# Gated delta attention, RWKV mixing and routed FFN in one kernel: other orders of work on ACT and DVE, and the out-projection by three fp32r terms with no state update in a head's last chunk

**Trace summary.** The page is one execution under the profiler, slowest core; times in us unless marked ns, Lnnn a source line. Parts: engine busy times, 40 slices in busy tenths (PEclk is TensorE's granted clock), DMA queues, the critical chain, the costliest instruction groups (busy, mean ns, idle before and its releaser), DMA issues. The chain is left out here.

```text
span 3697.6 us, 75469 instructions
## 1 busy us (share of the span) xinstructions
PE 3171.6 (86%) x27888; PEld 2381.9 (64%) x27888; DVE 2802.7 (76%) x6451; ACT 1711.3 (46%) x5514; POOL 903.5 (24%) x1345
## 2 busy tenths in 40 slices
PE   1899999889999989989999989898989898428789
PEld 0777777777777777767777767676767776313344
DVE  4677777777777777777777777777777777599985
ACT  3445545454555554545455555455545554222221
POOL 0112222112222222222122212122222221365541
PEclk6899999999999999999999999999999998668999
DMA  5332322222323232322232323232223321200000
GB/s 221 95 91 81 91 81 88 80 86 75 94 79 94 69 96 65 91 83 90 82 91 82 90 77 90 77 94 79 90 84 89 83 82 24 74 12 17 23 9 17
DMA packets 398221, 288.44 MB, mean 78 GB/s; under 512 B 230016, under 2 KB 361216, under 8 KB 379904
## 3 DMA queue, kind: packets, MB, share of 16 engines
q1 hardware_dynamic: 397856, 283.62, 25.5%
HBM read 232.84 MB, written 50.73 MB: 77 GB/s over the span
## 5 line engine op out<-in xcount | busy, mean ns | idle before, releaser
L928 DVE SCALAR_TENSOR_TENSOR conv<-xb,convw,conv 128x512 f32<-128x512 f32 x768 | 570.7, 750 | 69.6 <-ACT conv L654 51.3
L473 PE MATMUL bank<-wout,onT 128*128 128x512 f32 x1024 | 533.5, 646 | 17.0 <-issue 17.0
L494 PE MATMUL bank<-w_hi,x_hi 128*128 128x256 f32 x1024 | 323.2, 316 | 151.4 <-ACT conv L654 151.4
L485 PE MATMUL bank<-x_hi,w_hi 128*128 128x512 f32 x1024 | 431.5, 421 | 18.1 <-DVE w_lo L934 14.9
L985 POOL TENSOR_TENSOR small<-small,half 128x4 f32<-128x4 f32 x64 | 64.7, 1011 | 1496.9 <-DVE small L761 1496.9
L485 PE MATMUL bank<-x_hi,w_lo 128*128 128x512 f32 x1024 | 401.2, 392 | 0.0
L485 PE MATMUL bank<-x_lo,w_hi 128*128 128x512 f32 x1024 | 400.8, 391 | 0.0
L995 POOL TENSOR_SCALAR De<-Dl,small 128x128 f32<-128x128 f32 x512 | 356.5, 714 | 118.1 <-ACT Dl L607 118.1
L650 ACT ACTIVATE xb<-bank 128x512 f32<-128x512 f32 x256 | 151.1, 590 | 406.5 <-PE bank L485 218.9
L494 PEld LDWEIGHTS bank<-w_hi,x_hi 128*128 128x128 f32 x1024 | 216.3, 211 | 180.4 <-ACT conv L654 177.7
L918 DVE TENSOR_TENSOR acc<-bank,acc 128x512 f32<-128x512 f32 x256 | 172.3, 689 | 183.2 <-PE bank L473 181.2
(11 more groups left out here) (205 smaller groups left out, 7116.4 us busy)
## 6 DMA issues: line engine op xcount, KB each, us to landing
x_hi<-x_hi_scratch SPq DMA_DIRECT2D x64, 1024.0 KB, 5.0
x_lo<-x_lo_scratch SPq DMA_DIRECT2D x64, 1024.0 KB, 8.1
decay<-decay_scratch SPq DMA_DIRECT2D x64, 512.0 KB, 5.5
M_scratch<-M SPq DMA_DIRECT2D x128, 256.0 KB, 2.3
w_raw<-in_w_proj SPq DMA_DIRECT2D x64, 384.0 KB, 5.5
Tc<-T_scratch SPq DMA_DIRECT2D x64, 128.0 KB, 2.4
wout<-in_w_out SPq DMA_DIRECT2D x16, 512.0 KB, 3.2
xT<-in_x_chunks SPq DMA_DIRECT2D x1, 4096.0 KB, 12.7
```

The lines of the kernel that those rows point to most:

```text
L473: mm = pe.matmul(banks[4 + b][:], lhsT=onT[:, j, b, :], rhs=t["wout"][:, j, :], start=j == 0, stop=j == 1)
L485: mm = pe.matmul(banks[j % 2][:].rearrange("p (b t) -> p b t", b=B), lhsT=t[f"w_{p}"][:, k, j, :], rhs=t[f"x_{q}"][:, k], start=i == 0, st ...
L494: mm = pe.matmul(banks[half][:, i * 256:(i + 1) * 256], lhsT=t[f"x_{p}"][:, k, b, :], rhs=t[f"w_{q}"][:, k, 4:6, :], start=n == 0, stop=n ...
L928: dve.scalar_tensor_tensor(out=y3, in0=xb[:, :, i:i + C], scalar=t["convw"][:, j, i:i + 1], in1=y3, op0=ALU.mult, op1=ALU.add).then_inc(on ...
```

**Old kernel.**

| | us |
|---|---|
| three runs | 3694.45, 3695.97, 3705.48; median 3695.97 |
| profiled execution, its time | 3699.39 |
| its span, first to last instruction | 3697.6 |
| PE busy (share of the span) | 3171.6 (86%) |
| DVE busy | 2802.7 (76%) |
| ACT busy | 1711.3 (46%) |
| POOL busy | 903.5 (24%) |
| mean granted clock of TensorE | 0.938 |

**Computes.**

```python
mixed = silu(causal_conv(x @ w_qkv, taps=4)); q, k, v = split(mixed)   # z = x @ w_z
q, k = l2norm(q) * DK ** -0.5, l2norm(k)
def step(Sm, inp):                       # a scan over 512 tokens
    q_, k_, v_, g_, b_ = inp
    Sm = Sm * exp(g_)
    delta = (v_ - k_ @ Sm) * b_
    Sm = Sm + outer(k_, delta)
    return Sm, q_ @ Sm
og = o * silu(z)
on = og * rsqrt(mean(og * og) + EPS) * norm_w
x = layernorm(x + on.reshape(B, S, 4096) @ w_out)
```

**Change tried.**

- w_out comes from memory half by half (512 columns of one value head) into `wout_raw`, the second half issued behind the load of Tc; in each head's first stage ACT copies it to `wout_hi` (fp32r) and POOL subtracts to `wout_lo`. ACT's `turn` writes `onT_hi` in fp32r and a new DVE `turn` writes `onT_lo` = bank * norm_w - onT_hi. `out` makes 6 fp32r matmuls of 512 columns instead of 2 fp32 ones, and waits for onT_lo and wout_lo.
- In a head's last chunk (`grows(s)` false) the copy of K, De, PE's `update` and the state's update are left out: nothing reads that state.
- ACT: `project(r+2, 2)` goes ahead of `lengths(r)`, `project(r+2, 3)` and `gate(r+2, 0)` right behind it; `silu(r+2, 1)` and `(r+2, 2)` go behind `normed(r)`, `silu(r+2, 3)` behind `join_a`; of the weights' `split`s only the first stays ahead of `join_a`, the third and fourth go behind `join_b`.
- DVE: `decays` is made one stage earlier, behind the second `out` (in place, in E, whose DMA now waits for P); `factors` goes ahead of `taps(r+2, 1)`, `taps(r+2, 3)` behind the first `out`; the new `turn` stands between the first and the second half of the solve; the weights' `split(r+3, 0)` goes behind the solve, `split(r+3, 2)` behind all `out`s.
- The squares of k and q are written over their own bank, not to an SBUF tile.
- Counters of semaphores follow (`grown`, `scaled`). Order of calls on PE is as before.

```diff
+OUT_TERMS = [(j, a, b) for j in range(HJ) for a, b in PAIRS]
+    grows = lambda s: s % NC < NC - 1
+    grown = lambda s: 3 * (s // NC) + min(s % NC, 3)
 # sync
+        def fetch_wout(h, j):
+            if h + j:
+                sp.wait_ge(on["wout_lo"], HJ * h + j)
+            sp.dma_start(t["wout_raw"][:], a["w_out"][h, :, j]).then_inc(on["d_wout"], 16)
...
             if 0 <= i and i % NC == 0:
-                sp.dma_start(t["wout"][:], a["w_out"][i // NC]).then_inc(on["d_wout"], 16)
+                fetch_wout(i // NC, 0)
...
+            if 0 <= i and i % NC == 0:
+                fetch_wout(i // NC, 1)
...
-                    sp.wait_ge(on["E"], 2 * p)
-                sp.dma_start(t["decay"][:]...
+                    sp.wait_ge(on["P"], 2 * p)
+                sp.dma_start(t["E"][:]...
 # tensor
         def update(s):
+            if not grows(s):
+                return
...
         def out(s, b):
...
-            pe.wait_ge(on["onT"], 2 * s + 2)
-            pe.wait_ge(on["d_wout"], 16 * (s // NC + 1))
-            for j in range(HJ):
-                mm = pe.matmul(banks[4 + b][:], lhsT=onT[:, j, b, :], rhs=t["wout"][:, j, :], start=j == 0, stop=j == 1)
+            pe.wait_ge(on["onT_lo"], 2 * s + 2)
+            pe.wait_ge(on["wout_lo"], HJ * (s // NC + 1))
+            for i, (j, p, q) in enumerate(OUT_TERMS):
+                mm = pe.matmul(banks[4 + b][:], lhsT=t[f"onT_{p}"][:, j, b, :], rhs=t[f"wout_{q}"][:, j, :], start=i == 0,
+                               stop=i == len(OUT_TERMS) - 1)
 # scalar, lengths_kq
-                    op = act.activation(t["junk"][:, n], bank[:, b * C:(b + 1) * C], ACT.Square, accum_out=t["sums"][:, n:n + 1])
+                    op = act.activation(row, row, ACT.Square, accum_out=t["sums"][:, n:n + 1])
 # scalar, loop
             if state:
                 update(r)
+                if r % NC == 0:
+                    split_wout(r // NC, 0)
             if ahead:
                 silu(r + 2, 0)
+                project(r + 2, 2)
             if state:
                 lengths(r)
             if ahead:
-                project(r + 2, 2)
+                project(r + 2, 3)
+                gate(r + 2, 0)
+            if state:
+                normed(r)
+                if r % NC == 0:
+                    split_wout(r // NC, 1)
+            if ahead:
                 silu(r + 2, 1)
-                project(r + 2, 3)
                 silu(r + 2, 2)
-            if state:
-                normed(r)
-            if ahead:
-                gate(r + 2, 0)
-                silu(r + 2, 3)
             if state:
                 turn(r)
...
                 join_a(r + 1)
+            if ahead:
+                silu(r + 2, 3)
             if fresh:
                 split(r + 3, 1)
-                split(r + 3, 2)
             if solve:
                 join_b(r + 1)
             if fresh:
+                split(r + 3, 2)
                 split(r + 3, 3)
 # vector
+        def turn(s):
+            for j in range(HJ):
+                hi_j, lo_j = (t[name][:, j].rearrange("p b s -> p (b s)") for name in ("onT_hi", "onT_lo"))
+                dve.wait_ge(on["onT_hi"], 2 * s + j + 1)
...
+                dve.scalar_tensor_tensor(out=lo_j, in0=banks[6 + j][:], scalar=t["normw"][:], in1=hi_j.bitcast(F32), op0=ALU.mult,
+                                         op1=ALU.subtract).then_inc(on["onT_lo"], 1)
 # vector, loop
-            if solve:
-                decays(r + 1)
...
                 output(r)
                 update(r)
+                factors(r)
             if ahead:
                 taps(r + 2, 1)
-            if state:
-                factors(r)
-            if ahead:
                 taps(r + 2, 2)
-                taps(r + 2, 3)
             if solve:
                 x_part(r + 1, 0)
+                y_part(r + 1, 0)
+            if state:
+                turn(r)
+            if solve:
+                x_part(r + 1, 1)
+                y_part(r + 1, 1)
             if fresh:
                 split(r + 3, 0)
-            if solve:
-                y_part(r + 1, 0)
-                x_part(r + 1, 1)
-                y_part(r + 1, 1)
             if state:
                 out(r, 0)
+            if ahead:
+                taps(r + 2, 3)
             if fresh:
                 split(r + 3, 1)
             if state:
                 out(r, 1)
-            if fresh:
-                split(r + 3, 2)
+            if ahead:
+                decays(r + 2)
             if state:
                 out(r, 2)
                 out(r, 3)
             if fresh:
+                split(r + 3, 2)
                 split(r + 3, 3)
 # gpsimd
+        def split_wout(h, j):
...
+            pool.wait_ge(on["wout_hi"], HJ * h + j + 1)
+            pool.tensor_tensor(t["wout_lo"][:, j], t["wout_raw"][:], t["wout_hi"][:, j], ALU.subtract).then_inc(on["wout_lo"], 1)
...
             if state:
+                if r % NC == 0:
+                    split_wout(r // NC, 0)
                 factors(r)
+                if r % NC == 0:
+                    split_wout(r // NC, 1)
```

More of the change, by code:

```diff
@@ L30 @@
 OLD = -1e38
-TERMS = [(k, a, b) for k in range(KT) for a, b in (("hi", "hi"), ("hi", "lo"), ("lo", "hi"))]
-SETUP_SEMS = "d_first d_in d_scratch x_split ones zeroed cleared ab yrow exs w_plus ln gates cums others ends betas tokens tok_copied".split()
+PAIRS = (("hi", "hi"), ("hi", "lo"), ("lo", "hi"))
+TERMS = [(k, a, b) for k in range(KT) for a, b in PAIRS]
+OUT_TERMS = [(j, a, b) for j in range(HJ) for a, b in PAIRS]
+SETUP_SEMS = "d_first d_in d_scratch x_split ones zeroed ab yrow exs w_plus ln gates cums others ends betas tokens tok_copied".split()
 ATTENTION_SEMS = """d_x d_w0 d_w1 d_conv d_decay d_ends d_wout d_M d_N d_T d_Tc
@@ L39 @@
     E last kq_turned K_read squares n2 r2 nk cum cf ncum wq gram M P v_turned Vn
-    base Tc Uc X Xc Y T64 U_diag Y4_read XF xf UF U_done
-    KS R QS O_state TR Dl De PD O_sum og SD S_first S_next ss f ron on on_turned onT out_proj acc""".split()
+    base Tc Uc X Xc Y T64 Y4_read XF xf UF U_done
+    KS R QS O_state TR Dl De PD O_sum og SD S_first S_next ss f ron on on_turned onT_hi onT_lo wout_hi wout_lo out_proj acc""".split()
 TAIL_SEMS = """d_wkv d_ffn d_ctx0 d_ctx1 d_ctx2 d_ctx3 d_out0 d_out1 fills
@@ L71, in decoder_kernel @@
         with ExitStack() as attn:
-            for name, *shape in (("level", Q), ("tok", B, NC, 2 * HV), ("normw", 1), ("convw", 4, TAPS), ("wout", HJ, D),
+            for name, *shape in (("level", Q), ("tok", B, NC, 2 * HV), ("normw", 1), ("convw", 4, TAPS), ("wout_raw", D),
                                  ("U0", 8, 128), ("U1", 8, 128)):
@@ L96, in decoder_kernel @@
                                  ("Tc", 8, Q), ("Uc", 8, Q), ("Xc", 8, Q), ("xf", 8, 64), ("S", B, HJ, DH), ("R", B, HJ, DH),
-                                 ("Dl", B, HJ, DH), ("De", B, HJ, DH), ("O", B, HJ, DH), ("onT", HJ, B, C),
+                                 ("Dl", B, HJ, DH), ("De", B, HJ, DH), ("O", B, HJ, DH),
                                  ("ss", 8), ("f", 8), ("ron", 8)):
                 sb(attn, name, 128, *shape)
-            for name, *shape in (("x_hi", KT, B, C), ("x_lo", KT, B, C), ("w_hi", KT, 6, 128), ("w_lo", KT, 6, 128)):
+            for name, *shape in (("x_hi", KT, B, C), ("x_lo", KT, B, C), ("w_hi", KT, 6, 128), ("w_lo", KT, 6, 128),
+                                 ("wout_hi", HJ, D), ("wout_lo", HJ, D), ("onT_hi", HJ, B, C), ("onT_lo", HJ, B, C)):
                 sb(attn, name, 128, *shape, dtype=F32R)
@@ L889, in update @@
         def update(s):
[L890 removed]
+            if s % NC == 0 or not grows(s):
                 return
             for half in range(2):
[L893 removed]
+                dve.wait_ge(on["SD"], 2 * grown(s) + half + 1)
                 dve.wait_ge(on["QS"], 2 * (later(s) + 1))
```

66 lines of the change are left out of this document (39 added, 27 removed).

**Estimate beforehand.** PE bounds the kernel, but a DVE chain decides when ACT serves it. Stages sum to 178.4 us a head against 190.3; 11.9 less over 15.5 heads is 184 us, giving 3512 us, range 3425 to 3610 for 8 in 10.

**Outcome.** The kernel now needs 5.1% less time.

The changed kernel takes 3513.3 us (median of 4 runs, 3510.1 to 3517.0), the kernel before beside it 3700.7 (4 runs). The ratio is 0.949, with an interval of 0.946 to 0.952. The profiled execution spans 3508.0 us where that of before spans 3697.6, and TensorE's mean granted clock is 0.958 (0.938 before). The forecast was 3512.

A forecast was written before the change was run, and what follows sets the result against it.

The forecast's parts named there:

- The walk: One stage followed through DVE, ACT and PE: types 0 to 3 take 42.1, 43.7, 48.9, 43.7 us, 178.4 a head.
- P: Time in a stage when `y_part`, behind the first `out` in the solve's second half, ends: 37.05 us, 35.45 in type 0.
- Rival (b): DVE's chain is longer than walked: each stage loses 1.5 us more, 5.9 a head, 3605 us; chance 0.22.
- ACT's order: Projection evictions around `lengths`: `gate` starts at once; the L494 wait and the clock loss behind it go.
- `split(0)`: Type 1's solve: DVE's split waits 4.13 us for ACT; moved behind the solve, the stage takes 43.7 instead of 50.9.
- Type 2 pays: Late weight splits at type 1's end make type 2's M 5.2 us late: stage 48.9, now 49.2.
- Rival (a): Late splits of type 1 don't hold type 2: types 1 to 3 all take 43.7, 3431 us; chance 0.16.
- The out-projection: Six fp32r matmuls take 1.5 us a call instead of 1.88; PE gives back 0.4 a call, 6.4 a head.
- rival (d): The three terms gain nothing, and the freed waits come back on DVE: within 0.3% of now, 3696 us; chance 0.03.
- The update: Left out in type 3: PE gains 1.6 us and DVE 2.15, counted as nothing because both lie beside waits.
- Type 0 and the port: Type 0 takes 42.1 us with 1.27 for POOL's subtraction; a shared DVE-POOL port might add 0.9 a head, giving 3526.
- Rival (c): Many short stops keep PE's clock at 1.2 GHz for a large part of each stage: slower, 3758 us; chance 0.05.

The follow-up runs named there:

- moving the splits: Against the changed kernel with its out-projection back in fp32 (3503.2 us): late weight splits moved into the next stage behind `read`, `split(1)` behind `split(0)`; 3480.1 us.
- the best kernel: Changed kernel with fp32 out-projection, late weight splits moved into the next stage, and `taps(r+2, 1)` ahead of `factors` in types 0 and 3; 3453.8 us.
- the orders alone: Changed kernel with the out-projection back as 2 fp32 matmuls a call; orders of ACT and DVE and the left-out update stay; 3503.2 us.
- the run that was to move the subtraction alone: Changed kernel with w_out's halves split at the start of type 0, the first fetched in type 3; 3562.0 us.
- POOL's w_lo: Changed kernel with the four subtractions that make w_lo moved from DVE to POOL, and ACT's four splits ahead of `silu(r+2, 3)`; 3541.8 us.
- the old orders: Changed kernel with the calls of ACT and DVE in the order of before, three fp32r terms and left-out update kept; 3752.8 us.
- the kernel with the taps first: Changed kernel with DVE's `taps(r+2, 1)` ahead of `factors(r)` in types 0 and 3; 3507.3 us.

**Why the prediction was right, and where it was not.**

- **The walk.** Right to some tenths from `lengths` on. In the type 1 stage, from its start at 1268.80: gated output done at 21.6 (walked 22.7), `lengths` at 24.95 (25.1), `turn` at 34.5 (34.9), first `out` at 34.6 (34.9), P at 36.8 (37.05). That the output came 1.1 us early changed nothing, because ACT was evicting `project(2)` until 1291.31, 22.5 into the stage: two misses that cancel. By type 43.3, 43.6, 48.4, 43.05 against 42.1, 43.7, 48.9, 43.7, so the sum of 178.4 is right by misses that cancel, too, which is luck: type 0 is 1.2 longer and the others 0.1 to 0.65 shorter. The hit to 1 us is luck in part as well: expectations made by the same kind of walk missed eight of the twelve runs above by 22 to 98 us (the last of them through the run that it builds on). PE's arrival at 30.7 doesn't follow from the figures that the walk names (1671.24 less 1636.67 less 2.85 is 31.7); 30.75 was measured. Rival (b)'s 5.9 us a head give 3603, not 3605.
- **The clock.** Right in direction: the wait went, and the clock of the loop is 1.00 where it was 0.97. The prediction had the loss in its times of the stages before and gave it no term of its own. By the twelve heads it is some 3.8 of the 11.6 us a head, and where one call is moved back it is half of the loss (`project(2)`) or nearly all of it (`split(0)`).
- **ACT's order.** Right: the wait for `gate` went, and came back with one call. That this call brings little by itself was in no expectation with a large gain; the prediction priced the orders together and says nothing of it.
- **`split(0)`.** Right in the time of type 1: 7 us walked, 7.3 measured against the earlier trace rows. Its move back costs 3.9 us a head, but as 6.8 in type 1 less 2.9 in type 2, and through the clock more than through PE's waiting.
- **Type 2 pays.** Right in each step, in the stage shown: `split(1)` ends at P + 8.94 (walked 8.95), the w_hi behind the DMA at P + 13.1 (13.1), the last split at P + 14.9 (15.2). Rival (a) was wrong, and moving the splits shows what its condition was worth: 23 us, not 81. In the best kernel, of the 47.3 us of the type 2 stage shown PE is busy for 43.8, and `project` waits 0.8 for w_lo; what holds the rest stays open.
- **The out-projection.** The size was near (0.32 us a call for 0.4, 83 us in all), the sign on the time was not said. "PE gives back 0.4 a call, 1.6 a stage, 6.4 a head" reads as a gain, and the walk right behind it spends it: 1.2 of wait and 1.4 of DVE. The sentence that was missing is that this edit makes no gain at all. The first half of rival (d) said it, at a chance of 0.03 and tied to a second half that was false, and it was true: 3503.2 without the edit, 3513.3 with it, at the same ratio to before (0.949), so a loss isn't shown either.
- **The update.** Counted as nothing, 0 to 12 us.
- **Type 0 and the port.** This is the term that was mis-sized most, 1.2 us a head or 19 us. The walk charged POOL 1.27 for the subtraction, and POOL took 1.31. What it missed is what the subtraction does to DVE. DVE, then POOL, in a type 0 stage:

```profile
1249.14 0.17 DVE L939 TENSOR_TENSOR f<-ss,small 128x8 f32<-128x8 f32 x1 [4.26 <-ACT De L645]
...
1249.87 5.61 DVE L968 SCALAR_TENSOR_TENSOR conv<-xb,convw,conv 128x512 f32<-128x512 f32 x6
```

```profile
1249.81 1.31 POOL L1044 TENSOR_TENSOR wout_lo<-wout_raw,wout_hi 128x512 fp32r<-128x512 f32 x1
```

  The two j of taps take 5.61 instead of 4.55, 1.06 us more, while POOL's subtraction, which starts first, keeps its 1.31. With the orders alone, where there is no such subtraction, type 0 is 42.4 on the mean (walked 42.1, measured 43.3 with it). That kernel has no wait for a lo part either, and the run that was to move the subtraction alone was spoiled by its fetch, so the port's share of the 0.9 us between them is argued and not shown. The prediction put the longer of POOL's two durations as the price (3526), and looked at the wrong engine; the longer of its two rows (L1418) is also an addition and not a subtraction. The Trainium skill (SBUF — State Buffer, "SBUF: two separate sides") says that whichever operation starts first has the shared ports for its whole length and the other blocks. The 5.61 agrees with that, and the prediction had left "whichever" out. The 5.45 beside POOL's w_lo shows the block but not the rule of who wins: the two records start 0.01 us apart, DVE's first, and DVE's is the one that takes longer.
  The 4.26 us for which DVE idles is ACT's `lengths`, which in this type starts at 1246.66 behind `project(2)`, 1.8 us after the gated output is done: the move that frees `gate` costs here. This is in the orders alone too.
- **Rival (b)** is wrong: three short stops are there, but they don't add up to 1.5 us a stage. **Rival (c)** is wrong for this kernel, whose clock was 1.00 from 500 to 2500 us, and its mechanism is real: stages at 0.82 and 0.83 took 57.2 and 49.2 us in the old orders and in the kernel with the taps first. PE stops for 3.46 us in the one, by its timeline, and for 1.84 before `out` in the other; the 1.2 of the changed kernel left the clock whole in every stage shown.

**What to carry to other kernels.**

When two engines are both near their bound, walk one stage with both in one list of times: time saved on one of them counts only where it is the one that arrives last, and 83 us of PE's busy time were worth nothing here, while the place of one eviction in ACT's list was worth 130. Read the granted clock with every wait that a move takes away or adds: half of those 130 us, and nearly all of the 56 of `split(0)`, are PE's own work at the lower clock. Price a move together with what the other queues still hold behind it, since the same move alone gave 15. Work moved to POOL is not free for DVE when both read SBUF, and a fetch that waits for another engine doesn't belong ahead of one that the critical chain needs.

**What the runs showed of the hardware that was not expected.**

- An fp32 product of 2 matmuls of 512 columns took 1.88 us to the next group, and three fp32r terms, 6 matmuls, took 1.56; the first of the six cost 0.31, the ones behind it 0.22 to 0.24. So the three terms are only a sixth cheaper.
- DVE's copy of 32x256, 0.28 us alone, took 1.17 and 1.86 beside POOL's subtractions. The profile books this as busy time of DVE, not as a wait, so it shows only where durations of one line are compared.
- A small stop can cost more than its length: in the stage at a clock of 0.83 one of 1.84 us stands before 16 us at 1.2 GHz, and the first call of `out` in them takes 2.8 us instead of 1.56. It was the only one of 13 such stops behind which so long a stretch came.
